# Second layer's attention and the coupling net in one block of a transformer kernel

## What was changed

`coupling_layer` goes away as a block; its work is in the attention's function, now `second_layer`. The coupling's PSUM tiles are the attention's, its `cur` is the experts' weights, `twisted` lies in the attention's probabilities, and `result` as well as a twisted copy of `cur` in its values. The attention's last step and its drain are written out, with the runs 0 and 1 of the coupling net between them. Layer 1 reads one of four turned copies. The second move reads `cur` and its twist, made on GpSimd, and no longer x3 and two factors. The moments of the twisted tokens are taken from half of the channels of x3, before the second cycle. The inverse roots of the last layer norm are cut in pieces, and its scaling is spread over ScalarE, VectorE and GpSimd. The diff, cut to its core; in it P is 128, B 16, C 128, Q 32, and QUADS 4:

```diff
-def l1_layer(nc, k, rden_d, x1_d, eout_d):
+def second_layer(nc, k, rden_d, x1_d, eout_d, out):
...
+        cur = k["w_both"][:, :, :, :].rearrange("p i k (b c) -> p (i k b) c", c=C)
+        twisted = all_probs[:, :, :, :].rearrange("p i u (b c) -> p (i u b) c", c=C)
+        result = all_values[:, :, :, :].rearrange("p i j (b c) -> p (i j b) c", c=C)
+        cur_twisted = result
...
+        ps_t = [by_query[:, i, :] for i in two]
+        ps_1 = [ps_m[:, :], by_key[:, 0, :]]
+        ps_2 = [by_key[:, 1, :], ps_c[:, :, :].rearrange("p e n -> p (e n)")]
+        ps_3, ps_z = ps_d[:, :], ps_d[:, 0:HB]
+        ps_g = [ps_d[:, 0:BATCHES], ps_v[:, 0:BATCHES]]
...
-                    sp.dma_start(rden_d, rden[:, :]).then_inc(rden_out, 16)
+                    sp.dma_start(rden_d[b % 2], rden[:, :]).then_inc(rden_out, 16)
                     sp.wait_ge(rden_out, b * 16)
                     at_least(sp, divided, (b - 1) * QUADS)
-                    src = rden_d.rearrange("(u e r) n -> u e r n", u=2, e=2)
+                    src = rden_d[b % 2].rearrange("(u e r) n -> u e r n", u=2, e=2)
...
             def project(b, j):
                 if real(b):
                     if j == 0:
-                        pe.wait_ge(divided, (b + 1) * QUADS)
                         pe.wait_ge(v_sb, min(b + 3, B) * V_OUT)
+                        if b < B - 1:
+                            pe.wait_ge(divided, (b + 1) * QUADS)
                     for i in range(PAIRS):
+                        if j == 0 and b == B - 1 and i % 2 == 0:
+                            pe.wait_ge(divided, b * QUADS + i // 2 + 1)
                         last = pe.matmul(ps_v[:, j * C:(j + 1) * C], ctxs[b % 2][:, i, j * P:(j + 1) * P], w_o[:, i, :],
                                          start=i == 0, stop=i == PAIRS - 1)
...
+            def turn(n, g):
+                src, s = (x3 if n < HALVES else cur), n % HALVES
+                if n == 0:
+                    pe.wait_ge(max_done, B * PRE)
+                elif n == 1:
+                    pe.wait_ge(x3_step, (B // 2 + 2 * g + 2) * X3)
+                else:
+                    pe.wait_ge(moved, (n - 2) * GROUPS + g + 1)
+                at_least(pe, x3T_sb, n * GROUPS + g - 1)
+                for j in range(GB):
+                    last = pe.transpose(ps_t[g % 2][:, j * P:(j + 1) * P], src[:, s * HB + g * GB + j, :], ident[:, :])
+                last.then_inc(t_ps, 1)
+            def layer1(n, g):
+                pe.wait_ge(x3T_sb, n * GROUPS + g + 1)
+                if n == 0 and g == 0:
+                    pe.wait_ge(rows_sb, B * 2)
+                elif n == 0 and g == 1:
+                    pe.wait_ge(p_sb, B * PRE)
+                at_least(pe, h1_sb, n * GROUPS + g - 1)
+                pe.matmul(ps_1[g % 2], w1[:, :], x3T[g][:, :], start=True, stop=True).then_inc(h1_ps, 1)
...
+            def last_step():
+                b = B - 1
+                scores_by_key(b, 2)
+                context(b, 0)
+                scores_by_key(b, 3)
+                context(b, 1)
+                denominators(b, 0)
+                turn(0, 0)
+                scores_by_key(b, 4)
+                context(b, 2)
+                scores_by_key(b, 5)
+                context(b, 3)
+                denominators(b, 1)
+                turn(0, 1)
+                scores_by_key(b, 6)
+                context(b, 4)
+                layer1(0, 0)
+                scores_by_key(b, 7)
+                context(b, 5)
+                denominators(b, 2)
+                turn(0, 2)
+                context(b, 6)
+                turn(0, 3)
+                context(b, 7)
+                denominators(b, 3)
+            def first_run():
+                layer1(0, 1)
+                layer1(0, 2)
+                layer2(0, 0)
+                layer1(0, 3)
+                global_layer(0, 0)
+                project(B - 2, 0)
+                global_layer(0, 1)
+                project(B - 2, 1)
+                global_layer(0, 2)
+            def second_run():
+                layer2(0, 1)
+                turn(1, 0)
+                turn(1, 1)
+                layer3(0)
+                layer1(1, 0)
+                turn(1, 2)
+                layer4(0)
+                layer1(1, 1)
+                layer1(1, 2)
+                layer2(1, 0)
+                project(B - 1, 0)
+                project(B - 1, 1)
+                turn(1, 3)
+                layer1(1, 3)
+            def run(n):
+                layer2(n - 1, 1)
+                turn(n, 0)
+                if n == HALVES:
+                    global_layer(1, 0)
+                turn(n, 1)
+                layer3(n - 1)
+                if n == HALVES:
+                    global_layer(1, 1)
+                layer1(n, 0)
+                turn(n, 2)
+                if n == HALVES:
+                    global_layer(1, 2)
+                layer4(n - 1)
+                layer1(n, 1)
+                turn(n, 3)
+                layer1(n, 2)
+                layer2(n, 0)
+                layer1(n, 3)
...
+            def last_step():
+                b = B - 1
+                exponential(b, 2)
+                exponential(b, 3)
+                context_out(b, 0)
+                exponential(b, 4)
+                copy_out(0, 0)
+                exponential(b, 5)
+                context_out(b, 1)
+                copy_out(0, 1)
+                exponential(b, 6)
+                exponential(b, 7)
+                context_out(b, 2)
+                copy_out(0, 2)
+                copy_out(0, 3)
+            def first_run():
+                gelu1(0, 0)
+                gelu1(0, 1)
+                context_out(B - 1, 3)
+                gelu1(0, 2)
+                gelu2(0, 0)
+                gelu1(0, 3)
+                for i in range(G):
+                    global_gelu(0, i)
+            def second_run():
+                gelu2(0, 1)
+                copy_out(1, 0)
+                copy_out(1, 1)
+                gelu3(0)
+                gelu1(1, 0)
+                copy_out(1, 2)
+                tanh4(0)
+                gelu1(1, 1)
+                gelu1(1, 2)
+                gelu2(1, 0)
+                copy_out(1, 3)
+                gelu1(1, 3)
+            def run(n):
+                gelu2(n - 1, 1)
+                copy_out(n, 0)
+                if n == HALVES:
+                    global_gelu(1, 0)
+                copy_out(n, 1)
+                gelu3(n - 1)
+                if n == HALVES:
+                    global_gelu(1, 1)
+                gelu1(n, 0)
+                copy_out(n, 2)
+                if n == HALVES:
+                    global_gelu(1, 2)
+                tanh4(n - 1)
+                gelu1(n, 1)
+                copy_out(n, 3)
+                gelu1(n, 2)
+                gelu2(n, 0)
+                gelu1(n, 3)
...
+            def twisted_moments(s):
+                m = moment.batch(s)
+                for g in range(GROUPS):
+                    blocks = slice(s * HB + g * GB, s * HB + (g + 1) * GB)
+                    m.did(dve.tensor_reduce(mean_t[:, blocks], x3[:, blocks, Q:3 * Q], AX.X, ALU.add))
...
+            def move_second(n, g):
+                s = n % HALVES
+                dve.wait_ge(cur_twisted_set, s * GROUPS + g + 1)
+                for j in range(GB):
+                    t = s * HB + g * GB + j
+                    last = dve.scalar_tensor_tensor(cur[:, t, :], cur_twisted[:, t, :], coupling[:, 1, t:t + 1], cur[:, t, :],
+                                                    ALU.mult, ALU.add)
+                last.then_inc(moved, 1)
...
+            def last_factors(s, part, roots, steps):
+                blocks, n = slice(s * HB + part.start, s * HB + part.stop), part.stop - part.start
+                dve.wait_ge(root_set, roots)
+                dve.tensor_tensor(factors[:, :, blocks], both[:, :, part],
+                                  rstd[:, part].unsqueeze(1).broadcast_to([P, 2, n]), ALU.mult).then_inc(factor_step, 1)
+                dve.wait_ge(factor_step, steps + 1)
+                dve.scalar_tensor_tensor(shift[:, blocks], factors[:, 1, blocks], -1.0, mean_t[:, blocks], ALU.mult, ALU.mult)\
+                   .then_inc(factor_step, 1)
...
+            def last_step():
+                reciprocals(B - 2)
+                add_attention(B - 3)
+                third_input(B - 3)
+                set_up()
+                for g in range(GROUPS):
+                    token_sums(0, g)
+                reciprocals(B - 1)
+                for j in range(QUADS):
+                    divide(B - 2, j)
+            def first_runs():
+                add_attention(B - 2)
+                third_input(B - 2)
+                global_part(0)
+                token_sums(1, 0)
+                token_sums(1, 1)
+                couple(0)
+                move_first(0, 0)
+                for j in range(QUADS):
+                    divide(B - 1, j)
+                move_first(0, 1)
```

(172 more changed lines are left out.)

493 lines of the change are left out of this document (158 added, 335 removed).

## The program it belongs to

```python
x = layernorm(x + attn0(x)); x = layernorm(x + moe(x))       # first layer, untouched
# second layer: causal attention, 16 heads, d_k 8, d_v 64, Wo: 1024 -> 128
x = layernorm(x + attn1(x))                                  # x3 in the kernel
# coupling, on x seen as [16 batches, 256 tokens, 128 channels]
gf = global_net(x.mean(axis=1, keepdims=True))               # 128 -> 64 -> 32 -> 1, gelu, sigmoid
out = x
for _ in range(3):
    tf = coupling_net(out)                                   # 128 -> 128 -> 64 -> 32 -> 1
    coupling = 0.1 + adaptive_range * (0.7 * gf + 0.3 * tf - 0.5) * 2.0
    out = out + coupling * twist(out)                        # twist: [p_r, -p_i, -o_r, o_i]
x = layernorm(x + out)
```

## Where the time went without the edit

| What | us |
|---|---|
| median of 3 runs | 943.27 |
| the profiled execution | 940.97 |
| its span | 939.2 |
| TensorE matmul busy | 787.7 (84%) |
| VectorE busy | 560.2 (60%) |
| ScalarE busy | 464.4 (49%) |
| GpSimd busy | 311.9 (33%) |
| first transpose of the coupling block | 848.64 |

### One profiled run, no edit

One profiled execution on the slowest core, in us unless ns is written; L12 is line 12 of the kernel. 1 busy time (PEld: TensorE's weight loads), 2 busy tenths in 40 slices (PEclk: granted clock), 3 DMA queues, 4 the chain that ended last, 5 costly groups with the idle time before them and its releaser, 6 DMA issues. The chain is left out here.

```text
span 939.2 us, 19825 instructions
## 1 busy us (share of the span) xinstructions
PE 787.7 (84%) x7317; PEld 445.9 (47%) x7317; DVE 560.2 (60%) x1572; ACT 464.4 (49%) x734; POOL 311.9 (33%) x460
## 2 busy tenths in 40 slices
PE   1588999998938999359999999999999999848981
PEld 0234444444425778224555555555555555534430
DVE  4558999999541111244667666666667766333584
ACT  0467888877812222025545544444545545305662
POOL 3022333333327000334444434344444332204135
PEclk9989999999958999778999999999999999977996
DMA  1275333333205554121444333334444332220003
GB/s 26 71 236 132 91 94 100 96 94 90 68 28 126 149 146 117 50 76 46 98 97 97 83 85 80 81 72 92 91 96 97 86 86 52 51 51 0 1 1 89
DMA packets 111707, 78.06 MB, mean 83 GB/s; under 512 B 12272, under 2 KB 103088, under 8 KB 111616
## 3 DMA queue, kind: packets, MB, share of 16 engines
q1 hardware_dynamic: 107984, 71.16, 30.5%
q0 software_dynamic: 3344, 5.56, 2.2%
q10 hardware_dynamic: 288, 0.13, 0.1%
HBM read 37.86 MB, written 13.63 MB: 55 GB/s over the span
## 5 line engine op out<-in xcount | busy, mean ns | idle before, releaser
L1383 DVE TENSOR_REDUCE l_neg_max<-l_by_query 128x6 bf16<-128x768 f32 x128 | 122.6, 958 | 130.5 <-PE l_by_query L1129 129.8
L1455 POOL TENSOR_SCALAR_AFFINE_SELECT l_probs<-l_probs 128x512 f32<-128x512 f32 x128 | 89.4, 698 | 186.9 <-ACT l_probs L1258 186.8
L494 ACT ACTIVATE l_probs<-l_ps_s,minus_bound 128x1024 f32<-128x1024 f32 x128 | 137.9, 1116 | 2.9 <-PE l_ps_s L368 1.9
L1258 ACT ACTIVATE l_probs<-l_by_key 128x768 f32<-128x768 f32 x128 | 103.8, 811 | 66.2 <-PE l_by_key L1159 61.9
L1174 PE MATMUL l_ps_c<-l_probs,l_values 128*64 128x256 f32 (+1 forms) x1024 | 113.5, 343 | 0.0
L1198 PE MATMUL l_ps_v<-w_o,l_ctx 128*128 128x128 f32 x512 | 69.2, 292 | 15.3 <-DVE l_ctx L1401 15.3
L1174 PEld LDWEIGHTS l_ps_c<-l_probs,l_values 128*64 128x64 f32 x1024 | 62.9, 138 | 39.7 <-issue 21.2
L383 PE MATMUL l_ps_o<-l_probs,l_vpad 128*32 128x256 f32 x1024 | 80.9, 399 | 0.2
L1105 PE MATMUL l_ps_v<-w_v,l_xT 128*128 128x512 f32 x128 | 72.9, 652 | 0.4 <-ACT l_values L1279 0.4
L1198 PEld LDWEIGHTS l_ps_v<-w_o,l_ctx 128*128 128x128 f32 x512 | 63.2, 201 | 21.1 <-DVE l_ctx L1401 15.7
L1279 ACT ACTIVATE l_values<-l_ps_v 128x512 f32<-128x512 f32 x64 | 38.1, 596 | 60.0 <-PE l_ps_v L1105 59.0
(11 more groups left out here) (246 smaller groups left out, 1448.7 us busy)
## 6 DMA issues: line engine op xcount, KB each, us to landing
l_rrep<-rden_d SPq DMA_DIRECT2D x32, 512.0 KB
q_ring<-l_parts SPq DMA_DIRECT2D x192, 64.0 KB
k_ring<-l_parts SPq DMA_DIRECT2D x192, 64.0 KB
w<-in_L_ffn_w_dram SPq DMA_DIRECT2D x32, 256.0 KB, 2.9
disp_d<-zeros SPq DMA_DIRECT2D x8, 320.0 KB, 3.5
l_xin<-in_L_attn_x_dram SPq DMA_DIRECT2D x16, 128.0 KB, 2.9
l_xr<-in_L_attn_x_dram SPq DMA_DIRECT2D x16, 128.0 KB, 2.3
x_d<-l_x SPq DMA_DIRECT2D x16, 128.0 KB, 2.1
```

The costliest lines, as they stand in the source:

```text
L494: act.activation(probs[c % RING][:, :], ps_s[c % 2][:, :], ACT.Exp, bias=k["minus_bound"][:, :], scale=SCALE).then_inc(probs_sb, 1)
L1258: act.activation(probs[c % P_RING][:, :, 0:N + P], by_key[:, :, 0:N + P], ACT.Exp, scale=SCALE).then_inc(p_sb, 1)
L1383: dve.tensor_reduce(neg_max[:, :, half, :, h].rearrange("p a u -> p u a"), by_query[:, :, 0:3 * P].rearrange("p u (a q) -> p u a q", a=3), ...
L1455: pool.affine_select(out=corners, in_=corners, compare_op=ALU.is_ge, fill=0.0, base=0, pattern=[[0, 4], [1, P]], channel_multiplier=-1).th ...
```

## Forecast, written ahead of the run

Where the change acts, the prediction took the kernel to be bound by a chain, not an engine. Head 28, tail 5, second move 1, less 1 of cost, made 33 us off 943.3: 910 us, range 903 to 919.

## Measured

The kernel now needs 3.1% less time.

The kernel after took 913.90 us, the median of 4 runs (912.22 to 915.20), against 943.56 us before, the median of 4 runs. The ratio is 0.9685, 95% interval [0.9648, 0.9722]: 29.7 us, or 3.1%, less. The profiled execution has a span of 911.7 us.

The account below looks back on a forecast made before the run.

Parts of the forecast that it names:

- shorter head: Attention's drain and the coupling net's start: reordered contexts and coupling work filling the drain's waits save 28 us.
- shorter tail: Last layer norm and coupling: scaling over three engines, roots in pieces and earlier token moments give back 5 us.
- cheaper second move: Coupling's second move: it gets shorter, with the new twist on GpSimd off the path, 1 us saved.
- cost in the last attention step: Attention's last step: copies and turns slipped into it cost about 1 us.
- Run 2 starts at 844: Coupling net after the last layer norm, which ends near 842: starts at about 844 instead of 872.35, 28 us saved.
- The broadcast for batch 15 lands near 829: Drain's denominators of batch 15: the broadcast, about 7 us, needs batch 14's division, ending near 821.5, and lands near 829.
- the division stands five microseconds before the 834.00 of before: Batch 15's division in the drain: the broadcast it needs lands near 829, five before the earlier 834.00.
- The rival, 946 us: Later coupling runs: clock near 0.62 gives back 25 us, small roots 10, time 946; slower had chance 0.02.

Follow-up runs that it names:

- run 0: Not a follow-up kernel: a run of the coupling net inside the kernel, which the prediction has fill the drain's waits; no time of its own is given.

## Afterwards

### Why the prediction was right, and which of its steps missed

The forecast was 910 us, 33 us less than before, by a shorter head (28 us, all that is saved before the net's run 2), a shorter tail (5 us), a cheaper second move (1 us) and 1 us of cost in the last attention step. Measured were 913.9 us, 29.7 us less. Direction, size and mechanism held, several of its steps did not.

The largest cause of the outcome is that the attention's drain (what is left of it after its last step) and the coupling's first two runs, which stood one after the other, now overlap: TensorE, idle for all of the ten microseconds from 825 to 835 before, is busy for all of them after. With these two runs held back until the drain was over, and the rest as changed, the kernel took 928.3 us and not 913.9. Counted from the same point of the code its trace ended 11.4 us later, and run 2 started 13.2 us later. The whole change is worth 28.5 us so counted, and no other single part of it is as large.

Times from here on are counted from VectorE's inversion of the denominators of batch 14, which stands ahead of all that the change moves; the forecast's times, which were said on the trace of before, are less its 801.77.

- *The head saves 28 us, and the copies and turns slipped into the last attention step cost 1.* Together 27 us were forecast and 24.7 came, from 70.58 to 45.84 us at the start of run 2. The reason given, that coupling work fills the drain's waits, is 13.2 of them. Putting the last two contexts ahead of projection 14, with VectorE's order to match, is 3.8 by the traces of two kernels and 1.7 by their medians, whose ranges overlap. What is left is read from traces and was not undone by itself: 2.8 us because projection 15 starts by pairs of contexts and runs at a better clock; 2.3 us because no block boundary stands between the last layer norm and the first turn (2.94 us before, 0.66 without); and 2.6 us because the two global nets no longer stand alone behind runs 0 and 1: one is spread among their layers and one moves behind the start of run 2 (23.71 us before, 21.11 with the coupling held back and the old order of the drain).
- *The last attention step's cost of 1 us.* It was sized too small. With the copies and turns of run 0 in that step the inversion of batch 15 comes 17.13 us after that of batch 14, and without them 14.30: 2.8 us. It was forecast at about 15.2, and the end of projection 15 (forecast 37.2, measured 38.6) and of the layer norm (40.2 and 41.6) came 1.4 us late in its wake.
- *Run 2 starts at 844, which is 42.2.* It started at 45.84, 3.6 us late. Of these, 1.4 us are those of the layer norm. The forecast then gave 2 us from the layer norm to run 2, and they were 4.2: a turn, a copy, layer 1 and a gelu follow each other, which takes 3.3 us even at full clock, and the low clock adds 0.9.
- *The clock behind the wait.* The forecast counted the layer norm and not what the idle time ahead of it does to the clock. TensorE waits 3.1 us for the last layer norm; from 845 to 850 us its granted clock is 0.59 (most of the time at 1.2 GHz, the lower of its two levels), and layers 1 and 2 take 2.03 and 1.98 us in place of 1.1. With three matmuls put into the wait, whose result nobody reads, the clock stayed at 1.00 and the trace ended 2.75 us earlier. This is the largest part of the 4.5 us by which 28.5 fell short of 33, and 1.8 of it lie behind the start of run 2.
- *The broadcast for batch 15 lands near 829, and the division stands five microseconds before the 834.00 of before.* The broadcast had ended by 28.3, about 1 us after the forecast's 27.2. The division missed: it started 1.3 us later than before (33.51 against 32.23), since VectorE has it behind the first coupling and its first move. It cost nothing at the end: TensorE had work without a gap until it took up projection 15, and through it. The step was wrong, and the sum did not hang on it.
- *The tail gives back 5 us.* The last coupling starts 0.3 us after its tanh and not 5.2, which is 4.9 us. With the scaling and roots of before put back alone the kernel took 917.9 us, 4.0 more by the medians and by the traces. Right in size, with 1.0 us of it not undone by itself.
- *The shorter second move gives 1 us.* From the start of run 2 to the last tanh the kernel after takes 49.7 us against 48.2 before, so 1.4 us are lost there and not 1 won. Behind the filled wait the same stretch takes 47.8 us. It also holds the second global net, whose matmuls take 0.9 us and which stood ahead of run 2 before; by these numbers the move gives about 1.3 us, an estimate, and the clock is what hid it.
- *The rival, 946 us, by a clock near 0.62 through runs 2 to 5 and small roots as dear as large ones.* Its own numbers, 33 us won and 35 given back, add up to 945. Neither came. The clock was low only at the start of run 2, in the window up to 855 us, and 1.00 in each window from 855 to 895 us, and a root of 4 columns took 1.0 us against 2.9 for one of 16.

The parts add up as follows. The 24.7 us at the start of run 2 are 13.2, 3.8, 2.8, 2.3 and 2.6. The stretch from there to the last tanh takes back 1.4, the last coupling's earlier start gives 4.9, and what stands behind it gives 0.3, which makes 28.5. Of the 13.2, the interleaving delays the drain by 4.5 us and saves 17.7 us behind it.

### What to carry to other kernels

When one stage ends in a chain of waits and the next can start on data that is already there, write the end of the first and the begin of the second as one program, and look in each engine's fixed order for what stands ahead of the chain's next link. Do not price a wait of TensorE at its length alone: look at the granted clock behind it, and move other work into the wait.

### What the runs showed of the hardware that was not expected

- A wait of 3.1 us on TensorE was followed by a granted clock of 0.59 and then 0.73, each over five microseconds, in a kernel that had run at 1.00 from 800 us on. A layer of two 128x512 fp32 passes took 2.03 us behind it against 1.12 us with the wait filled by work whose result nobody reads. With the coupling held back, a projection took 5.44 us behind a wait of 5.0 us and 5.63 behind one of 3.8, and 4.0 us in the kernel after, where nothing was waited for.
- The same work ahead of the changed part ended between 799.3 and 806.6 us in six profiled executions. This spread of 7 us is larger than three of the effects measured here, so the spans of single profiles can't be compared; times counted from a common instruction can.
- GpSimd's power takes 1.0 us for 4 columns and 2.9 us for 16. From these two, some 0.4 us are fixed and 0.16 us go with each column, an estimate. It gives 0.7 us for 2 columns, and the layer norm's root of 2 columns took 0.71.
